# Stacks of q and k terms: repeated in DRAM by the write, read back as one transfer of 96 rows

**Profile.** How to read it: one execution, slowest core, us unless ns; L and a number is a source line. 1 busy time by engine, 2 the same in 40 slices (tenths; PEclk the granted TensorE clock), 3 DMA queues, 4 the chain that set the end, 5 groups by cost and what they waited for, 6 DMA issues and landing times. The chain is left out here.

```text
span 768.7 us, 14288 instructions
## 1 busy us (share of the span) xinstructions
PE 606.1 (79%) x5234; PEld 521.6 (68%) x5234; DVE 424.7 (55%) x1090; ACT 343.0 (45%) x708; POOL 316.1 (41%) x381
## 2 busy tenths in 40 slices
PE   4453775968979898898888950898989899898993
PEld 4342554756757676666665640798989899898992
DVE  4233353664857766777756553564654646465631
ACT  2201341533534444445433512666574747566550
POOL 4422362544535444444443633516244261615203
PEclk9766796897989999899987965799999999999997
DMA  8844364356545556544651111504224050501000
GB/s 266 218 95 118 96 161 93 92 131 121 122 114 126 140 108 139 130 122 125 140 132 37 32 56 38 148 20 160 80 89 142 24 156 10 163 12 44 23 7 26
DMA packets 48418, 77.93 MB, mean 101 GB/s; under 512 B 9656, under 2 KB 40370, under 8 KB 45276
## 3 DMA queue, kind: packets, MB, share of 16 engines
q1 hardware_dynamic: 38876, 64.18, 32.1%
q0 software_dynamic: 8704, 12.70, 6.5%
q10 hardware_dynamic: 768, 0.13, 0.1%
HBM read 52.66 MB, written 26.38 MB: 103 GB/s over the span
## 5 line engine op out<-in xcount | busy, mean ns | idle before, releaser
L406 POOL TENSOR_SCALAR_AFFINE_SELECT pt<-pt 128x512 f32<-128x512 f32 x128 | 81.1, 634 | 168.8 <-ACT pt L448 166.6
L448 ACT ACTIVATE pt<-C 128x512 f32<-128x512 f32 x128 | 76.4, 597 | 131.5 <-PE C L610 121.4
L784 DVE TENSOR_REDUCE mx<-S 128x4 f32<-128x512 f32 x128 | 87.1, 683 | 53.5 <-PE S L596 53.1
L1030 POOL DMA_INDIRECT out_dram<-ys,idx_out x48 | 51.7, 1076 | 141.5 <-DVE ys L1224 130.2
L593 PE MATMUL S<-maskb,identb 128*128 128x512 bf16 x128 | 56.0, 437 | 63.7 <-issue 48.6
L1237 DVE TENSOR_TENSOR hl<-gl,hh 128x324 fp32r<-128x324 f32 x128 | 63.4, 496 | 64.2 <-ACT hh L1071 46.2
L593 PEld LDWEIGHTS S<-maskb,identb 128*128 128x128 bf16 x128 | 12.7, 99 | 90.3 <-issue 84.3
L610 PE MATMUL C<-qs,ks 97*128 97x128 bf16 x512 | 55.5, 236 | 16.4 <-DMA qs<-nm 16.4
L1007 POOL DMA_INDIRECT xs<-h_rows,idx_in x48 | 54.1, 1127 | 15.8 <-issue 13.7
L1071 ACT ACTIVATE hh<-gl 128x324 fp32r<-128x324 f32 x128 | 59.9, 477 | 0.0
L596 PEld LDWEIGHTS S<-ks,qs 96*128 96x128 bf16 x512 | 44.5, 107 | 19.9 <-issue 8.0
(11 more groups left out here) (157 smaller groups left out, 1823.8 us busy)
## 6 DMA issues: line engine op xcount, KB each, us to landing
w_raw<-in_L_ffn_W_dram SPq DMA_DIRECT2D x16, 1024.0 KB
q_parts<-qp SPq DMA_DIRECT2D x16, 384.0 KB, 5.4
k_parts<-kp SPq DMA_DIRECT2D x16, 384.0 KB
qs<-q_parts SPq DMA_DIRECT2D x16, 384.0 KB
ks<-k_parts SPq DMA_DIRECT2D x16, 384.0 KB
h_rows<-h SPq DMA_DIRECT2D x16, 260.0 KB
qs<-q_parts SPq DMA_DIRECT2D x16, 256.0 KB
ks<-k_parts SPq DMA_DIRECT2D x16, 256.0 KB
```

Source lines behind the costliest of these rows:

```text
L406: pool.affine_select(out=buf[:, :, :], in_=buf[:, :, :], compare_op=ALU.is_ge, fill=0.0, base=0, pattern=[[0, 4], [1, S]], channel_multipl ...
L448: act.activation(pt[u % 4][:, :, :], bC[u % 2][:, :].rearrange("p (j t) -> p j t", j=4), ACT.Exp, scale=SCALE).then_inc(a_exp, 1)
L784: dve.tensor_reduce(mx[g.slot][:, 4 * (u % QUADS):4 * (u % QUADS) + 4, u // QUADS], bS[u % 2][:, :].rearrange("p (j t) -> p j t", j=4), AX ...
```

**Starting point.**

| what | before |
|---|---|
| time, median of 3 runs | 772.36 us (770.59 to 772.79) |
| the profiled execution | 770.47 us, span 768.7 us |
| TensorE busy | 606.1 us (79%) |
| VectorE, ScalarE, GpSimd busy | 424.7, 343.0, 316.1 us |
| SyncE's queue (q1) | 64.18 MB, 32.1% of 16 engines' span |
| `q_parts` write, 384 KB, issue to landing | median 5.4 us |

**Reference program.**

```python
q = jnp.einsum('hkd,bsd->bhsk', q_w, X)          # 16 heads of 16, 32 sequences of 128
k = jnp.einsum('hkd,bsd->bhsk', k_w, X)
scores = jnp.einsum('bhqk,bhsk->bhqs', q, k) * scale
scores = jnp.where(causal, scores, -jnp.inf)
attn = jax.nn.softmax(scores, axis=-1)
```

**Patch.** Each part is written to DRAM as often as its stack repeats it, in three writes for each tensor. Each stack is then one read of 96 rows. The semaphore counts follow.

```diff
-    qparts = [nc.dram_tensor(f"q_parts{i}", [PARTS, D, GT], BF16) for i in range(RING)]
-    kparts = [nc.dram_tensor(f"k_parts{i}", [PARTS, D, GT], BF16) for i in range(RING)]
+    qparts = [nc.dram_tensor(f"q_parts{i}", [6, D, GT], BF16) for i in range(RING)]
+    kparts = [nc.dram_tensor(f"k_parts{i}", [6, D, GT], BF16) for i in range(RING)]
...
-            def stacks_q(parts, stacked, done):
-
-                at = 0
-                for part, times in enumerate((3, 2, 1)):
-                    sp.dma_start(stacked[at:at + times * DK, :, :],
-                                 parts[part].rearrange("(d h) t -> d h t", d=DK).unsqueeze(0)
-                                 .to_broadcast([times, DK, H, GT])).then_inc(done, 16)
-                    at += times * DK
-
-            def stacks_k(parts, stacked, done):
-
-                at = 0
-                for count in (3, 2, 1):
-                    sp.dma_start(stacked[at:at + count * DK, :, :],
-                                 parts[0:count].rearrange("a (d h) t -> (a d) h t", d=DK)).then_inc(done, 16)
-                    at += count * DK
...
-                    sp.dma_start(qparts[g.slot][:, :, :].rearrange("a (p k) t -> p a (k t)", p=P),
-                                 qp[:, :, :, :].rearrange("p a k t -> p a (k t)")).then_inc(d_qw, 16)
+                    for at, part, n_terms in ((0, 0, 3), (3, 1, 2), (5, 2, 1)):
+                        sp.dma_start(qparts[g.slot][at:at + n_terms].rearrange("a (p k) t -> p a (k t)", p=P),
+                                     qp[:, part:part + 1].rearrange("p a k t -> p a (k t)")
+                                     .to_broadcast([P, n_terms, KC * GT])).then_inc(d_qw, 16)
                     hold(sp, p_k3, g.times(1, 1))
-                    sp.dma_start(kparts[g.slot][:, :, :].rearrange("a (p k) t -> p a (k t)", p=P),
-                                 kp[:, :, :, :].rearrange("p a k t -> p a (k t)")).then_inc(d_kw, 16)
+                    for at, n_terms in ((0, 3), (3, 2), (5, 1)):
+                        sp.dma_start(kparts[g.slot][at:at + n_terms].rearrange("a (p k) t -> p a (k t)", p=P),
+                                     kp[:, 0:n_terms].rearrange("p a k t -> p a (k t)")).then_inc(d_kw, 16)
...
-                    hold(sp, d_qw, g.times(16, 16))
-                    stacks_q(qparts[g.slot], qs[g.slot], d_q[g.slot])
-                    hold(sp, d_kw, g.times(16, 16))
-                    stacks_k(kparts[g.slot], ks[g.slot], d_k[g.slot])
+                    hold(sp, d_qw, g.times(48, 48))
+                    sp.dma_start(qs[g.slot][0:KS_ROWS, :, :], qparts[g.slot].rearrange("a (d r) t -> (a d) (r t)", d=DK)
+                                 ).then_inc(d_q[g.slot], 16)
+                    hold(sp, d_kw, g.times(48, 48))
+                    sp.dma_start(ks[g.slot][0:KS_ROWS, :, :], kparts[g.slot].rearrange("a (d r) t -> (a d) (r t)", d=DK)
+                                 ).then_inc(d_k[g.slot], 16)
...
-                    wait(act, w_done, g.times(16))
+                    wait(act, w_done, g.times(48))
...
-                            wait(pe, d_q[g.slot], g.round(48, 48))
-                            wait(pe, d_k[g.slot], g.round(48, 48))
+                            wait(pe, d_q[g.slot], g.round(16, 16))
+                            wait(pe, d_k[g.slot], g.round(16, 16))
```

**Effect.** The edit saved 12.7% of the run time.

The kernel after takes 672.04 us (median of 10 runs, 669.02 to 681.73). In the same session the kernel before takes 768.29 us (766.28 to 777.55). The ratio is 0.8733, 95% interval 0.8695 to 0.8772: faster by 96 us, well beyond the 57 us that were forecast.

What follows compares the result with a forecast made beforehand. The prediction took attention to be bound by TensorE's 78.8 us of waits for stacks read by few DMA engines. It kept about 57 us of them: 772.4 - 57 = 715 us, range 688 to 748 us, chance of faster 0.91.

Steps and rivals of the forecast that it cites:

- the cause: Attention phase: TensorE waits 78.8 us for stacks, as q transfers with 3 and 2 repeats outermost use only that many engines.
- this tail: End of a group's transfers, 237 to 239 us: DMA share 0.18, about 3 of 16 engines, 71 GB/s; some 6 us expected to go.
- The extra writes: 384 KB more writes for q and as much for k: 1.5 us more each, 3 us in the latency.
- The discount: Attention waits: some come back as other waits and doubled writes take engine time, so about 57 of 78.8 us are kept.
- The floor of a step: From one q write to the next: 20.4 us in the step to 217.19 us, most of which shows no stack wait.
- the last seven steps: Late attention steps, averaging 23.2 us: they can give 7 x 2.9 = 20 us.
- The eight steps ahead of them: Early attention steps: they can give most of the other 58 us of waits.
- The way to the other side: Reads and writes of 8 KB rows limited by DRAM: 2 x 1.5 us more in 16 steps, 820 us; slower had chance 0.06.

**Why the prediction found the cause and missed the size.**

**The cause is right.** In the kernel before, the DMA share stood at 0.18 at the end of each group's transfers. The prediction read this tail as about 3 of 16 engines at work, because the reads of the q stack (`qs`, which holds q's parts 3, 2 and 1 times) had their repeat, 3 and then 2, outermost, and it expected the waits of TensorE in front of a group's score matmuls (S, and C behind it) to go with the tail. That is the main cause of the measured gain. With the kernel after changed only so that the same rows are read with 3, 2 and 1 terms outermost (and unused rows in DRAM behind each term), the time went back to 777.8 us (768.3 before, 672.0 after); with 6 outermost it was 713.4 us, and the tail's share rose from 0.17 to between 0.32 and 0.35. With the repeat split into six transfers of 16 rows in the kernel before, and nothing repeated in DRAM, it was 699.2 us against 770.0: 71 of some 96 us, with more transfers than before and only the number of engines raised.

The Trainium skill, "DMA: Bandwidth & Descriptors", in "Why a DMA increments its semaphore by 16 and not by 1", says that a transfer takes the largest number of engines up to 16 that divides the slowest dimension of both sides. The trace agrees: 3/16 = 0.19 and 6/16 = 0.38 stand beside 0.17 to 0.18 and 0.32 to 0.35.

**The extra writes cost less than the tail that went.** Right: the forecast priced them at 3 us in the latency and expected the removed tail to outweigh them. From the issue of q's write to that of its stack's read a median of 5.5 us passed in the 16 groups before and 4.6 us after, with twice the bytes. With six reads of 16 rows and nothing repeated it was 3.3 us, which puts the price of the doubled writes at some 1.3 us, an estimate. The old 384 KB write had queued behind the last group's tail: in that kernel of six reads, which has no such tail, the same write landed in a median of 2.6 us and not 5.4.

**The discount was wrong.** This is the first step that failed. The prediction kept 57 of 78.8 us of waits, expecting the rest to come back as other waits. Only 6.7 us of waits in front of S and C stayed, and TensorE's time outside matmuls fell by 69.7 us: 12.7 us more than forecast. The floor of a step, from one write of q to the next, was set too high as well: the one step that showed no wait for a stack took 20.4 us and was taken for what a step costs, which gave 20 us for the last seven steps. These went from 162.7 to 130.9 us, 18.7 us each, and so gave 31.8 us. The eight steps ahead of them gave 57.5 us (196.1 to 138.6 us), close to the 58 us that the forecast had for them before its discount. Both figures hold what the clock, below, gave back.

**The clock was left out.** This is the second step that failed, and the larger part of the miss: the sum had no term for the busy time of TensorE, which fell by 26.9 us, and 57 + 12.7 + 26.9 = 96.6 us is the span's difference. The fall is in attention. Windows from 15 us to where attention ends, first before and then after (TensorE's busy time behind the length; clock third from the end):

```profile
15.00:469.87 454.87, 341.97 (x3484) 267.13 (x3484) 261.01 (x744) 168.50 (x319) 197.25 (x249) 0.84 0.48 117
```

```profile
15.00:368.18 353.18, 313.34 (x3483) 246.09 (x3481) 257.38 (x744) 166.94 (x319) 197.95 (x249) 0.92 0.67 186
```

In the kernel before, stalls in front of S were followed by stretches at half clock. Windows of one such place (clock third from the end), and two groups of the same four score matmuls from its timeline (start, us):

```profile
219.00:221.00 2.00, 0.00 (x0) 0.00 (x0) 1.19 (x3) 0.00 (x0) 0.52 (x1) 0.93 0.47 171
221.00:223.00 2.00, 1.56 (x10) 1.03 (x10) 0.51 (x1) 0.08 (x1) 0.00 (x0) 0.50 0.39 138
...
225.00:227.00 2.00, 2.00 (x11) 2.00 (x11) 0.38 (x1) 0.60 (x1) 1.64 (x3) 0.50 0.59 79
227.00:229.00 2.00, 2.00 (x24) 1.52 (x24) 1.26 (x3) 0.60 (x1) 0.11 (x1) 0.87 0.83 115
```

```profile
221.82 0.63 PE L596 MATMUL S<-ks,qs 96*128 96x128 bf16 x4
...
228.66 0.39 PE L596 MATMUL S<-ks,qs 96*128 96x128 bf16 x4
```

TensorE stood still for 4 us; the granted clock was then 0.50 (1.2 of 2.4 GHz) until about 227 us, and four such matmuls took 0.63 us there and 0.39 us after it. So a stall of 4 us cost more than 4 us. Over the run the granted clock rose from 0.886 to 0.932, and from 130 to 300 us from 0.89 to 1.00. All that was in the trace of before.

**Transfers of few rows cost something too.** The prediction had no gain for the k half. With the k half alone on the kernel before (k's parts repeated in DRAM, its stack one read of 96 rows) the time was 759.9 us, 10 us less than the 770.0 us there, although k's reads of 48, 32 and 16 rows show no narrow tail. In the kernel before with q's reads split into six, whose k side is the old one, the share falls from 0.70 to 0.03 at a group's end:

```profile
226.00:228.00 2.00, 2.00 (x23) 1.71 (x21) 0.30 (x3) 0.52 (x1) 0.64 (x1) 1.00 0.70 174
228.00:230.00 2.00, 1.07 (x16) 0.74 (x12) 1.97 (x5) 1.43 (x3) 0.72 (x1) 1.00 0.03 8
```

With the kernel after changed only so that q's 96 rows are read by six transfers of 16, the DMA engines were busy 0.81 from 130 to 300 us for 185 GB/s; with one transfer 0.75 for 199 GB/s. In time, the six reads alone stayed 27 us behind the kernel after. The q half of the change alone took 685.6 us (0.8800 of the kernel before), the k half with six reads of q's repeated rows 680.6 us (0.8762); the whole change is at 0.8733. So each of these two kernels has most of the 27 us back, and the gains of their steps are not to be added up. Why a transfer of 16 adjacent rows moves less for the same engine time was not tested. The Trainium skill, "SBUF — State Buffer", in "Door 1: The DMA port swizzle", says that DMA bandwidth depends on how many of 16 ports the partitions reach, four adjacent partitions sharing one; that would fit, but no run here shows a port.

**What the repeats in DRAM bring by themselves is open.** The main gain doesn't need them: 71 us came from six reads of 16 rows without any. With the k half in place and q read by six transfers of 16 rows, attention ended at 383.2 us with q's repeats written to DRAM and at 381.6 us without them; but against the kernel before on its own chip the first gained 95 us (91 to 100) and the second 85 us (80 to 90). The two ran on different chips.

**The way to the other side did not occur.** The kernel would have become slower if reads and writes of 8 KB rows were limited by DRAM; the 768 KB reads of q and k landed in medians of 7.0 and 8.8 us, and the core's transfers went from 101 to 135 GB/s over the span.

**What to carry to other kernels.**

When the DMA share stands at a small multiple of 1/16 for microseconds while a consumer waits, look for a transfer whose outermost dimension is that multiple, and put a dimension that 16 divides outermost; here that paid even at the price of more bytes. Price a stall of TensorE with the matmuls at half clock behind it, not by its length alone. Before discounting a wait, see whether another wait really stands behind it.

**What the runs showed of the hardware that was not expected.**

A narrow transfer delays what is queued behind it and what other queues send: the 384 KB write of q landed in 5.4 us behind the tail and in 2.6 us without one, and the 8 KB row from ScalarE's queue held C for 16.4 us before, 8.5 us with 3, 2 and 1 terms outermost, and 0.4 us after. A scatter of slot numbers held VectorE for 13.2 us in the kernel after and for 32.3 us in the one with six 16-row reads and nothing repeated. And one chip granted TensorE 0.89 in the expert phase, in the profiled execution of a kernel with the same expert phase, where another granted 0.98; the kernel before took 795 us there and not 770.
